# Own keys by rows in one product with the values, and passed through the sort product by an identity

## What was changed

The `k` and `kn` jobs of the sorted chunks go. A new job `kv` multiplies a tile of tokens with the keys' and the values' weights of the chunk in one product (512 columns), eight jobs a chunk instead of four `v` and four `k`. The matrix R is kept beside an identity, so that one `kr` product of 128 columns gives the mixed keys and, unchanged, the own keys, both by columns; `kr` has eight banks a chunk instead of four, and ScalarE empties them instead of VectorE. There are two sets of keys. Queries are copied as they are, one copy a job, and a score product is two products of 64 rows and 32 columns. The loads of the query and output weights are split into smaller ones to order the heads anew, and both lists of steps are new.

```diff
-EMPTIED_BY = {..., "kn": "act", "vr": "act",
-              "logits": "dve", "kr": "dve", "out": "dve"}
+EMPTIED_BY = {..., "kv": "act", "vr": "act",
+              "logits": "dve", "kr": "act", "out": "dve"}
...
 TURN_ORDER = """
-    S0 v.1.0 E0 v.1.1 P0 k.1.0
-    S1 v.1.2 rt.1 k.1.1 T0 k.1.2 k.1.3 E1 next_norm.stats P1 v.1.3
-    S2 vr.1.0 vr.1.1 V0 vr.1.2 vr.1.3 ffn_norm.x1 kn.1.0 T1 E2 kn.1.1 kn.1.2 P2
-    S3 q.1.0 V1 kn.1.3 q.1.1 q.1.2 q.1.3 T2 E3 kr.1.0 kr.1.1 v.2.0 v.2.1 P3 v.2.2 kr.1.2 kr.1.3 rt.2 V2 ffn_norm.scale_y
-        T3
+    S0 kv.1.0 E0 P0 rt.1 kv.1.1
+    S1 kv.1.2 kv.1.3 kv.1.4 T0 kv.1.5 E1 kv.1.6 P1 kv.1.7
+    S2 vr.1.0 vr.1.1 V0 E2 P2
+    S3 kr.1.0 kr.1.1 T1 q.1.0 vr.1.2 vr.1.3 V1 kr.1.2 kr.1.3 q.1.1 T2 E3 next_norm.stats P3 kr.1.4 kr.1.5 q.1.2
+        ffn_norm.x1 V2 q.1.3 kr.1.6 kr.1.7 T3 kv.2.0
...
-    keys = sb("keys", 2 * KEYS + 2 * TOK)
+    keys = sb("keys", 4 * KEYS)
-    q_diag = sb("q_diag", 4 * TOK)
+    q_cols = sb("q_cols", 2 * TOK)
...
-        sp.dma_start(w_qkv[:, 0:1024], A["w_q"]).then_inc(w_qkv_loaded, 16)
-        load_x(1)
+        sp.dma_start(w_qkv[:, 0:256], A["w_q"][:, 0:256]).then_inc(w_qkv_loaded, 16)
+        for j in range(2):
+            for a in range(2):
+                sp.dma_start(view(w_qkv, 0, P, 256 + a * P + j * 64, [[256, 3], [1, 64]]),
+                             A["w_q"][:, 256:1024].rearrange("p (c h d) -> h p c d", c=3, h=4)[2 * j + a]).then_inc(q_loaded, 16)
...
+        load_x(1)
...
-        sp.dma_start(w_out[:, :].rearrange("p (n d) -> p n d", n=8),
-                     A["w_out"].rearrange("(n p) d -> p n d", p=P)).then_inc(out_loaded, 16)
+        sp.dma_start(w_out[:, 0:2 * D].rearrange("p (n d) -> p n d", n=2),
+                     A["w_out"][0:256, :].rearrange("(n p) d -> p n d", p=P)).then_inc(out_loaded, 16)
+        for j in range(2):
+            for a in range(2):
+                sp.dma_start(view(w_out, 64 * j, 64, (2 + a) * D, [[2 * D, 3], [1, D]]),
+                             A["w_out"][256:1024, :].rearrange("(c h p) d -> h p c d", c=3, h=4)[2 * j + a]).then_inc(out_loaded, 16)
...
                 elif kind == "q":
                     c, n = step[1:]
...
-                    for j in range(2):
-                        ins = nc.scalar.copy(view(q_diag, 64 * j, 64, n * 1024 + j * HALF, [[64, 2 * GROUPS], [1, HALF]]),
-                                             src[64 * j:64 * j + 64, :].rearrange("p (g q) -> p g q", q=HALF))
-                    ins.then_inc(work_act, 1)
+                    empty(step, q_cols[:, n * 512:n * 512 + 512], bank(banks, step))
...
+                elif kind == "kr":
+                    c, n = step[1:]
+                    pp, half, b = n // 4, n // 2 % 2, n % 2
...
+                    empty(step, both_keys(c, pp, b, half), bank(banks, step).rearrange("p (t a q) -> p t a q", t=4, a=2))
...
-                            moving = view(keys, 0, P, (0 if own_first(c) else KEYS) + pp * TOK + b * 64 + g * 8 + half * 4,
-                                          [[P, W], [KEYS, 2], [1, 4]])
-                            o = (pp * 16 + b * 8 + g) * P + half * 64
-                            last = nc.tensor.matmul(ps_s[64 * r:64 * r + 64, pos * 64:pos * 64 + 64], q_diag[:, o:o + 64], moving,
-                                                    start=True, stop=True)
+                            o = (pp * 16 + b * 8 + g) * 64 + half * HALF
+                            for j in range(2):
+                                moving = view(keys, 64 * j, 64, keys_of(c) + pp * TOK + b * 64 + g * 8 + half * 4,
+                                              [[P, W], [KEYS, 2], [1, 4]])
+                                at = 64 * r + HALF * j
+                                last = nc.tensor.matmul(ps_s[at:at + HALF, pos * 64:pos * 64 + 64], q_cols[64 * j:64 * j + 64, o:o + HALF], moving,
+                                                        start=True, stop=True)
...
+                elif kind == "kv":
+                    c, t = step[1:]
+                    nc.tensor.matmul(free_bank(step).rearrange("p (a e) -> p a e", a=2), xn_turned[:, t * P:t * P + P],
+                                     view(w_qkv, 0, P, 1024 + c * 256, [[1024, 2], [1, 256]]),
+                                     start=True, stop=True).then_inc(work_full, 1)
...
-                        w = free_pair(step, *((("kn", c, 3),) if n == 0 else ()))
-                        for t in range(W):
+                        pp, half = n // 4, n // 2 % 2
+                        w = free_pair(step, *((("rt", c), ("kv", c, W - 1)) if n == 0 else ()))
+                        for t in range(4):
                             for b, j in ((0, 0), (1, 1), (0, 1), (1, 0)):
-                                h = n + j
-                                last = nc.tensor.matmul(w[b][64 * j:64 * j + 64, t * 64:t * 64 + 64],
-                                                        k_nat[64 * b:64 * b + 64, t * 256 + h * 64:t * 256 + h * 64 + 64],
-                                                        r_t[64 * b:64 * b + 64, h * P + 64 * b:h * P + 64 * b + 64],
-                                                        start=True, stop=True)
+                                h = 2 * j + pp
+                                o = (4 * half + t) * 512 + h * 64
+                                last = nc.tensor.matmul(w[b][64 * j:64 * j + 64, t * P:t * P + P], nat[64 * b:64 * b + 64, o:o + 64],
+                                                        r_t[64 * b:64 * b + 64, h * P:h * P + P], start=True, stop=True)
```

More of the change, by code:

```diff
@@ L98, in layer_norm_rows, with emptied_by @@
     return last
-EMPTIED_BY = {"xt": "act", "at": "act", "gates": "dve", "prefix": "dve", "feats": "act", "ri": "act", "v": "act", "k": "act", "rt": "act", "q": "act", "kn": "act", "vr": "act",
-              "logits": "dve", "kr": "dve", "out": "dve"}
+EMPTIED_BY = {"xt": "act", "at": "act", "gates": "dve", "prefix": "dve", "feats": "act", "ri": "act", "v": "act", "k": "act", "rt": "act", "q": "act", "kv": "act", "vr": "act",
+              "logits": "dve", "kr": "act", "out": "dve"}
+def emptied_by(job):
+    return  EMPTIED_BY[job[0]]
@@ L116 @@
[L116 to L122, removed]
@@ new lines @@
+    S4 E4 kv.2.1 P4 kv.2.2
+    S5 ffn_norm.scale_y kv.2.3 kv.2.4 E5 kv.2.5 V3 T4 kv.2.6 P5 rt.2 kv.2.7
+    S6 E6 out.0.0 vr.2.0 vr.2.1 P6
+    S7 T5 kr.2.0 kr.2.1 out.0.1 kr.2.2 kr.2.3 V4 ffn_norm.y vr.2.2 vr.2.3 q.2.0 E7 q.2.1 T6 kr.2.4 kr.2.5 P7 q.2.2 V5
+        kr.2.6 kr.2.7 ffn_base q.2.3 ffn_norm.rows T7 kv.3.0 kv.3.1
+    S8 rt.3 at.0 V6 kv.3.2 kv.3.3 E8 kv.3.4 V7 kv.3.5 at.1 kv.3.6 kv.3.7 P8
+    S9 gates E9 gating.shift vr.3.0 vr.3.1 T8 gating.exp P9
+    S10 vr.3.2 vr.3.3 T9 next_norm.0 kr.3.0 kr.3.1 E10 out.1.0 P10 kr.3.2 kr.3.3
@@ L128 @@
+    S11 kr.3.4 kr.3.5 out.1.1 E11 V8 q.3.0 kr.3.6 kr.3.7 next_norm.1 q.3.1 q.3.2 gating.choose q.3.3 P11 T10 prefix
+        gating.locate gating.slots xt.0 V9
+    S12 xt.1 E12 k.0.0 k.0.1 V10 next_x T11 P12 v.0.0
+    S13 v.0.1 v.0.2 E13 P13 V11 out.2.0 T12 v.0.3
+    S14 E14 out.2.1 V12 feats.0 dispatch.0.4 feats.1 T13 k.0.2 P14
+    S15 q.0.0 V13 E15 dispatch.4.8 feats.2 P15 T14 q.0.1 q.0.2 logits.0 logits.1 V14 R.shift next_bias T15 k.0.3 R.exp
+        R.scale q.0.3 V15 out.3.0 out.3.1
 """
@@ L129 @@
 LAST_ORDER = """
[L130 to L147, removed]
+    kv.1.0 rt.1
@@ new lines @@
+    S0 kv.1.1 kv.1.2 E0 kv.1.3 P0
+    S1 kv.1.4 kv.1.5 kv.1.6 kv.1.7 E1 T0 P1
+    S2 vr.1.0 vr.1.1 V0 kr.1.0 kr.1.1 E2 P2
+    S3 kr.1.2 kr.1.3 ffn_norm.x1 q.1.0 T1 kr.1.4 kr.1.5 q.1.1 q.1.2 q.1.3 kr.1.6 kr.1.7 E3 T2 P3 V1
+    S4 vr.1.2 vr.1.3 kv.2.0 kv.2.1 E4 T3 P4 kv.2.2
+    S5 ffn_norm.scale_y V2 kv.2.3 kv.2.4 E5 rt.2 kv.2.5 T4 P5 V3
+    S6 kv.2.6 E6 kv.2.7 P6 T5 out.0.0 kr.2.0 kr.2.1
+    S7 vr.2.0 vr.2.1 E7 out.0.1 ffn_norm.y ffn_base kr.2.2 kr.2.3 P7 V4 kr.2.4 kr.2.5 q.2.0 T6 ffn_norm.rows q.2.1
+        vr.2.2 vr.2.3 V5 kr.2.6 kr.2.7 q.2.2 q.2.3 rt.3 kv.3.0
@@ new lines @@
+    S8 kv.3.1 T7 at.0 V6 kv.3.2 E8 at.1 V7 kv.3.3 P8
+    S9 T8 kv.3.4 kv.3.5 E9 gates gating.shift kv.3.6 kv.3.7 P9
+    S10 vr.3.0 vr.3.1 E10 out.1.0 P10 kr.3.0 kr.3.1 gating.exp T9 out.1.1 kr.3.2 kr.3.3
+    S11 q.3.0 gating.choose kr.3.4 kr.3.5 V8 E11 vr.3.2 vr.3.3 q.3.1 V9 q.3.2 kr.3.6 kr.3.7 q.3.3 P11 prefix
+        gating.locate T10
+    S12 E12 T11 ri.0 P12 V10
+    S13 gating.slots ri.1 V11 out.2.0 E13 P13 T12
+    S14 out.2.1 T13 dispatch.0.4 E14 P14 V12 ri.2 ri.3
+    S15 ri.4 T14 E15 V13 P15 ri.5 V14 T15 ri.6 V15 dispatch.4.8 out.3.0 out.3.1 ri.7
@@ L177, in __init__ @@
         for job in self.order:
-            who = EMPTIED_BY[job[0]]
+            who = emptied_by(job)
             self.nth[job] = (self.count["full"], self.count[who])
@@ L208, in kept_buffers @@
         A["kept"] = ExitStack()
-        A["hidden"] = [A["kept"].enter_context(nc.sbuf_tensor(f"hidden{i}", [P, W * 256], F32)) for i in range(2)]
```

(122 more changed lines are left out.)

26 lines of the change are left out of this document (7 added, 19 removed).

## The program it belongs to

```python
q = _merge_heads(x @ w_q, h)
k, v = jnp.split(x @ w_kv, 2, axis=-1)
...
feats = jnp.concatenate([bq.sum(2), bk.sum(2)], axis=-1)
R = jax.nn.relu(jnp.einsum('bud,bdv->buv', feats, W))
R = jax.nn.softmax(R, axis=-1)
bk_r = jnp.einsum('buv,bvtd->butd', R, bk)
bv_r = jnp.einsum('buv,bvtd->butd', R, bv)
bk2 = jnp.concatenate([bk_r, bk], axis=2)
bv2 = jnp.concatenate([bv_r, bv], axis=2)
dots2 = jnp.einsum('buie,buje->buij', bq, bk2) * dh ** (-0.5)
attn2 = jax.nn.softmax(dots2, axis=-1)
sink_out = jnp.einsum('buij,buje->buie', attn2, bv2)
```

## Baseline

| | |
|---|---|
| time, median of 3 runs | 710.55 us (709.3 to 710.64) |
| the profiled execution | 712.58 us, span 710.8 us |
| TensorE busy | 666.1 us, 94% of the span |
| VectorE busy | 448.1 us, 63% |
| ScalarE busy | 391.0 us, 55% |
| granted TensorE clock, mean | 0.993 |

### One profiled run, no edit

One profiled execution on the slowest core, in us unless ns is written; L12 is line 12 of the kernel. 1 busy time (PEld: TensorE's weight loads), 2 busy tenths in 40 slices (PEclk: granted clock), 3 DMA queues, 4 the chain that ended last, 5 costly groups with the idle time before them and its releaser, 6 DMA issues. The chain is left out here.

```text
span 710.8 us, 24761 instructions
## 1 busy us (share of the span) xinstructions
PE 666.1 (94%) x10294; PEld 492.7 (69%) x10294; DVE 448.1 (63%) x1187; ACT 391.0 (55%) x691; POOL 114.2 (16%) x159
## 2 busy tenths in 40 slices
PE   3899999999999998989999999999999799999995
PEld 2567768677677776776777777767776667766774
DVE  4197776764977766649687666677765646632244
ACT  6657475644675646537656565375665247444431
POOL 8400011004001100130011002200100400405560
PEclk9999999999999999999999999999999899999999
DMA  9385252504153443032534531441524402133317
GB/s 264 70 257 144 64 141 57 155 3 107 37 145 63 120 102 109 15 93 43 138 67 116 124 87 35 115 110 58 121 73 110 151 2 94 52 117 112 110 53 243
DMA packets 86424, 72.48 MB, mean 102 GB/s; under 512 B 7558, under 2 KB 79916, under 8 KB 86188
## 3 DMA queue, kind: packets, MB, share of 16 engines
q1 hardware_dynamic: 84012, 66.10, 35.1%
q0 software_dynamic: 2304, 4.81, 2.1%
HBM read 27.88 MB, written 25.31 MB: 75 GB/s over the span
## 5 line engine op out<-in xcount | busy, mean ns | idle before, releaser
L712 ACT COPY hidden<-work 128x512 f32<-128x512 f32 x120 | 68.7, 587 | 74.0 <-PE work L1231 57.1
L773 ACT COPY q_diag<-work 64x512 f32<-64x512 f32 x128 | 74.3, 580 | 24.9 <-PE work L1239 23.6
L1239 PE MATMUL work<-xn_cur,w_qkv 128*128 128x512 f32 x160 | 82.7, 622 | 4.0 <-ACT xn_turned L738 3.0
L1231 PE MATMUL work<-w_qkv,xn_turned 128*128 128x256 f32 x256 | 69.2, 404 | 2.5 <-ACT xn_turned L706 1.3
L1159 PEld LDWEIGHTS ps_so<-p_t,vals 64*64 64x64 f32 x3072 | 50.4, 135 | 25.7 <-issue 24.5
L1290 PE MATMUL work<-w_out,att_t 128*128 128x128 f32 x512 | 65.2, 282 | 0.0
L1486 ACT ACTIVATE hidden<-ps_h,cols 128x512 f32<-128x512 f32 x56 | 38.0, 689 | 49.4 <-PE ps_h L1683 47.9
L1290 PEld LDWEIGHTS work<-w_out,att_t 128*128 128x128 f32 x512 | 61.3, 195 | 5.6 <-issue 4.5
L1159 PE MATMUL ps_so<-p_t,vals 64*64 64x32 f32 x3072 | 55.7, 221 | 4.1 <-issue 2.4
L1113 PEld LDWEIGHTS ps_so<-keys,q_diag 128*64 128x64 f32 x1536 | 49.4, 139 | 12.5 <-issue 9.0
L1113 PE MATMUL ps_so<-keys,q_diag 128*64 128x64 f32 x1536 | 56.1, 227 | 1.0 <-ACT q_diag L773 1.0
(11 more groups left out here) (269 smaller groups left out, 1156.2 us busy)
## 6 DMA issues: line engine op xcount, KB each, us to landing
vals<-hidden SPq DMA_DIRECT2D x192, 64.0 KB
sorted_values<-known_cols SPq DMA_DIRECT2D x48, 256.0 KB, 4.1
vals<-sorted_values SPq DMA_DIRECT2D x24, 512.0 KB, 4.8
vals<-hidden SPq DMA_DIRECT2D x48, 80.0 KB
disp<-keys SPq DMA_DIRECT2D x1, 2112.0 KB, 8.8
xe_all<-disp SPq DMA_DIRECT2D x8, 264.0 KB, 4.1
x_sb<-in_x_dram SPq DMA_DIRECT2D x4, 512.0 KB, 7.3
moe<-keys SPq DMA_DIRECT2D x1, 2048.0 KB, 15.0
```

The costliest lines, as they stand in the source:

```text
L712: nc.scalar.copy(dst, src).then_inc(work_act, 1)
L773: ins = nc.scalar.copy(view(q_diag, 64 * j, 64, n * 1024 + j * HALF, [[64, 2 * GROUPS], [1, HALF]]), src[64 * j:64 * j + 64, :].rearrange( ...
L1231: last = nc.tensor.matmul(w[:, h * 256:h * 256 + 256], xn_turned[:, (2 * n + h) * P:(2 * n + h) * P + P], view(w_qkv, 0, P, 2048 + c * 256 ...
L1239: nc.tensor.matmul(free_bank(step, *xt(c, n)), w_qkv[:, o:o + P], tokens[:, part * 512:part * 512 + 512], start=True, stop=True).then_inc( ...
```

## On the chip

Run time went down by 1.2%.

The changed kernel took 702.25 us (median of 7 runs, 700.92 to 705.42) against 710.64 us (7 runs, 709.3 to 713.48): ratio 0.9884, 95% interval 0.9857 to 0.9911. It is faster by 8.4 us; the forecast was 2 us. Ratios compare fast runs alone; of all the runs told here one, of the plain queries alone, was slow.

The account below looks back on a forecast made before the run. TensorE, busy 666.1 of 710.8 us, was taken to bound the attention turns. Its own work netted -2 to +2 us, fewer stalls perhaps another 1 us; sum about -2 us, so 708.5 us, range 700 to 717.

Parts of the forecast that it names:

- Score units: Scores in the attention turns: twice as many products in 64x32 tiles, a unit staying near 1.15 us, at most 1 us over all.
- exchange of transposes for wider sort products: TensorE's 12 chunk passes: 24.7 us of key transposes go, 22.6 to 26.4 us of sort products come back, net -2 to +2.
- The new joint key-value jobs: TensorE's key-value products: stream as many columns as the two kinds of job they replace; nothing counted for them.
- Query eviction: ScalarE's query copies: 128 of 580 ns become 64, repaying the 1.9 us that the first scores waited.
- the exchange between the engines: ScalarE takes the key copies from VectorE in exchange for the halved query copies; no size given.
- Fewer stalls in the turns may give another 1 us: TensorE's stalls in the attention turns: fewer of them may save another 1 us.
- The feared hold-up by the split weight loads: Strongest way to slower: small weight loads delay the start, four sort pairs a pass add half-microsecond switches and waits: 718 us; slower 0.33.

## Review

### Why the prediction was right in direction and short in size

**Main cause.** The kernel became 8.4 us faster (702.25 against 710.64 us) mainly because TensorE waits less, above all at the end of the last turn; its cheaper products are the smaller part. Between the two profiled executions (spans 710.8 and 702.0 us) TensorE's waits before the experts, as its timeline names them, fell from 32.8 to 27.8 us, 4.4 of the 5.0 in the last turn. Of the 5.0, 3.5 are waits for ScalarE (those for its query copies fell from 4.2 to 0.9 us) and 1.4 are waits for which the profile shows no releaser. Score units took 2.1 us less, value units 1.2, and the exchange of transposes for wider sort products gave 0.5. These sum to the 8.8 us between the spans; what other jobs gained and lost cancels.

The order of the steps is part of this cause. The new order of the last four units, alone, took 3.7 us off the kernel before, and the old one put 2 to 3 us back onto the changed kernel. With the changed products under lists as near as possible to the old ones, the kernel took 718.94 us, 1.0% more than the kernel before, so the lists are worth about 16 us under these products (that arrangement is one of many; another old-like one might differ). The clock adds little between these two executions: a stretch at half clock in the old last turn, in which one score unit and one output job took 2.1 us longer than elsewhere, was absent from the new one, but the changed kernel had one in its first turn that cost 1.6 us.

**Exchange of transposes for wider sort products: right.** The prediction let 24.7 us of key transposes go and 22.6 to 26.4 us of sort products come back. Added up over the trace, 24.0 us went and the sort products grew from 27.2 to 50.3 us, 23.1. The new joint key-value jobs cost what the key and value jobs had cost (108.3 against 107.9 us). So the part of the change that looks largest gives about 0.5 us.

**Score units: counted the wrong way.** The prediction gave the 64x32 tiles up to 1 us more over all units, by the old sort pair with as many records. A unit took 1.03 us instead of 1.08 from its start to the next job's, and the 48 of the sorted chunks 50.2 us instead of 52.3: 2.1 us less.

**Query eviction: repaid in part, and the exchange on ScalarE was not free.** The prediction let the halved eviction repay the 1.9 us that the first scores waited for it. That wait became 0.8 us. In the two profiled executions the first scores still began at 35.2 us both times, because the same first value jobs ahead of them took 6.5 us instead of 5.3. Where these jobs took 6.4 us, the first scores began at 36.2 us with the old queries (the kernel before with the new order of its last four units) and at 35.3 with the plain ones (the changed kernel under old-like lists): about 1 us is repaid. With two copies a query job put back into the changed kernel it took 715.81 us, 13.6 more by the medians. ScalarE had taken 48 more key copies (51.5 us of key copies instead of 28.0), and another 37 us of copies did not fit without loss, though it is busy for only 53% of the span: TensorE's waits for query copies rose by 4.8 us in the profiled execution. A larger rise, 6.7 us, was in waits without a releaser, and how the copies bring it about is not shown. The prediction named the exchange between the engines and gave it no price; in turns ruled by short waits it had one.

**"Fewer stalls in the turns may give another 1 us": the step that failed.** This term was mis-sized: the waits came to 5.0 us. The order of the last four units, put alone into the kernel before, made it 0.6% faster (707.92 against 711.61 us), and put back to the old one in the changed kernel it cost 3.2 us by the medians and 2.0 by the ratios (705.43 us, intervals overlapping). Plain queries alone gave 0.4% (709.42 against 711.61 us, interval 0.1 to 0.7%). Both together gave 0.4% too (707.83 against 711.54 us, interval 0.1 to 0.7%), so the two do not simply add, and the rest of the 1.2% comes with the new products under their own lists. How that rest divides between products and lists stays open: neither was run free of the other, save with old-like lists.

VectorE's relief from 30.9 us of key copies was not run alone either; TensorE's waits for VectorE after the first job hardly moved (3.3 and 3.0 us). That the measured time lies within the stated 700 to 717 us is owed to the width of that range; the sum itself was 6 us off.

**The feared hold-up by the split weight loads did not come.** The prediction feared that small loads of the query and output weights delay the start and that each of four sort pairs a pass waits half a microsecond. The first scores began at 35.21 us against 35.16, and no load is named as what they waited for. At the 48 sort pairs TensorE waited 2.3 us in all: three times 0.4 us for a ScalarE copy, and three times 0.4 us inside a pair without a releaser.

### What to carry to other kernels

On an engine that is 94% busy, price an exchange of its products by start-to-start distances: it came out within 1 us here. Then read the list of its waits as a second account, and look behind waits of 1.5 us or more for a stretch at half clock: two such waits in the old last turn cost their own length and 2 us more, though others of that length cost nothing more. An engine at 53% can still set the pace of an order that was fitted to it: try the added or removed evictions alone before calling them free. And compare starts only between executions whose first jobs ran equally long.

### What the runs showed of the hardware

- TensorE's clock fell to 0.50, the 1.2 GHz level, around some waits of about 2 us and not around others. It fell with 1.61 and 2.09 us within one value unit of the kernel before (0.50 from 558 to 564 us) and with 1.70 us where two copies a query job were put back (0.66 over 249 to 254 us). It stayed full after 2.49 us ahead of the third turn's first scores in the kernel before (1.00 over 316 to 322 us) and after 2.48 us inside a score unit of the changed kernel with its old end put back (1.00 over 546 to 578 us). In the changed kernel it stood at 0.50 from 116 to 119 us, with no wait named since 104.2 us. Over the timed runs the mean granted clock was 0.990 for the kernel before (27 runs) and 0.994 for the changed one (7, at another time).
- Some waits without a releaser fall inside units, between the same records: after 57 of 64 in the changed kernel's first turn (0.92 us) and with two copies a query job (1.70 us). Such waits go with the loading of instructions. Over all eight profiled executions, TensorE had 47 such waits of more than 0.3 us between 40 and 570 us; 46 of them ended 1.2 to 1.8 us after a 16 KB packet on the DMA queue of instructions (q8) had ended, where a moment picked at random lies so behind a packet in about one case in ten. The 2.09 us in the kernel's old last turn ended at 558.96 us, 1.4 us after such a packet (556.47 to 557.54 us). That the instructions came late is the reading that fits; no run changed their loading, so it is not shown.
- Score products of rows 0 to 63 and of rows 64 to 127 write one PSUM bank, each to its own 32 partitions; 64 records took 1.03 us, no more than a value unit's 64 records, whose two row halves write two banks (1.07 us). The Trainium skill, TensorEngine Tiling (Array Packing), section "Gotcha 1: PSUM Pressure", says that different row tiles cannot access the same PSUM bank simultaneously and that software has to see to it. An estimate from the trace's rows: 512 columns in one key-value product took 0.96 us, so a unit's 32 products of 64 columns would take 3.8 us one after the other and 1.9 us two at a time. A row half has two of the tiles in use; at 1.03 us more than two products ran at once, so both row halves ran together. For writes to different quarters of the partitions this trace shows no cost; here the measurement decides.
